# A graph layer on one core: SyncE brings the last column of ten chunks row by row, one more pair is made by TensorE, and VectorE's step is rearranged

## The chip, the cores and the metric

The kernel runs on one core of one Trainium2 chip. A core has a matrix engine (TensorE, PE in the profile), a vector engine (VectorE, DVE), an activation engine (ScalarE, ACT), a general engine (GpSimd, POOL) and a queue engine (SyncE, SP). Each works through its own list of instructions in order and waits for others by semaphores. The metric is the device time in microseconds of one execution, lower is better.

## The reference

100,000 edges, sorted by their target `dst`, send messages to 6,250 nodes; all rows have 96 floats.

```
ea = edge_attr @ W_edge.T + b_edge
msg = relu(x[src] + ea)
aggr = segment_sum(msg, dst, num_segments=6250)
h = (1.0 + eps) * x + aggr
h = relu(h @ W1.T + b1)
return layernorm(x + (h @ W2.T + b2))
```

The costly part is `x[src]`: 100,000 rows of `x`, of 384 bytes each, picked by indices that are known only at run time.

## The kernel before

**Chunks.** The edges are cut into 98 chunks. Chunks 0 to 96 hold 1,024 edges, as 128 partitions with 8 columns (K = 8), edge e of a chunk at partition e // 8 and column e % 8; chunk 97 (LAST) holds 672, as 112 with 6 columns. Six slots (SLOTS) hold the inputs of six chunks, so GpSimd may run ahead of the rest.

**GpSimd** gathers `x[src]`: one indirect transfer for each column of a chunk (L302), 128 rows of x into `x_src`. It waits for the chunk's indices and for the slot to be free, which it is when VectorE has added chunk t - 6.

**SyncE** loads each chunk's indices (`load_src`), then targets and edge attributes (`load_rest`). In iteration u of its loop it waits until chunk u is gathered, loads the indices of chunk u + 6, waits until TensorE has turned chunk u and VectorE has taken its targets, and loads the rest of chunk u + 6 (L278 to L286).

**TensorE** does, in step t: turn the attributes of chunk t (L720, `tp`), project them (L733, `ep`), and sum the messages of chunk t - 1 into a window of 96 nodes with the one-hot of the targets (L765, `win_ps`). Every second step it does two matmuls for a tile of 128 nodes: `hidden` (L774) and `output` (L781).

**Pairs.** For 32 of the chunks (PAIRS, at 3, 6, 9 and so on to 96) TensorE makes the last two columns (TAKEN) of `x[src]` itself, and GpSimd gathers only six. x is kept in SBUF as three bf16 pieces for each of its 49 tiles of 128 rows; VectorE makes one-hots of the two columns' indices for each tile (`make_hots`, L512), and TensorE multiplies them with the pieces (`sum_hots`, L755, 98 matmuls a pair), summed in `side_ps`. The 49 tiles of a pair are spread in equal parts over the chunks since the pair before: one part of a step's matmuls follows the turning (`after_turn`), one the projection (`after_project`). A pair begins with `take_side` (VectorE, L496, copies the two columns of indices), `widen_side` (TensorE, L741) and `offset_side` (VectorE, L501), and ends with `join_side` (VectorE, L518).

**VectorE** in step t, in this order: `take_side` of the pair that begins; `take_dst` and `make_onehot` of chunk t (L557, L563); `norm` of a node tile; one-hots of the part after the projection; `add_chunk(t)`, which waits for the gather of chunk t and writes `msg` (L534); `offset_side`; one-hots of the part after the next turning; `join_side`; `add_window` of chunk t - 1 (L570), which waits for TensorE's window; `residual` of a node tile.

**ScalarE** in step t: `root` of a node tile (L365), two copies of the turned attributes (L343), two relus of chunk t - 1 (L352), `store` (L371), `hidden`.

The order within each engine is that in which the functions `one_window` are written. There is a second branch (`all_windows`) for targets that are spread widely, which these inputs don't take.

Of the kernel before, what the change touches and what calls it, by code (L numbers as in the profile page):

```python
# [6 lines left out]
I32 = mybir.dt.int32  # L7
# [6 lines left out]
P = 128  # L14
K = 8
# [3 lines left out]
TAKEN = 2  # L19
PAIRS = 32  # L20
PIECES = 3
BATCH = 7
LN_EPS = 1e-5


def build_gnn(nc, x, src, dst, edge_attr, w_edge, b_edge, eps, w1, b1, w2, b2, out):
# [28 lines left out]

    FIRST_PAIR = 3
    paired = [FIRST_PAIR + (i * (LAST - 1 - FIRST_PAIR)) // (PAIRS - 1) for i in range(PAIRS)]
    pair_of = {t: i for i, t in enumerate(paired)}
# [5 lines left out]
    for i, c in enumerate(paired):  # L64
# [3 lines left out]
        for n in range(parts):  # L68
            (after_project if n % 2 else after_turn)[begin + n // 2] = (i, cut[n], cut[n + 1])

    def shape_of(t):

        return (PL, KL) if t == LAST else (P, K)

    def pooled(t):

        return KL if t == LAST else (K - TAKEN if t in pair_of else K)

# [22 lines left out]
    def tile_rows(j):  # L101

        return P if j < XT else XREST

    def summed_by(j):

        return min(2 * j + 3, CHUNKS)

    with ExitStack() as ctx:
# [11 lines left out]
        attr = [sb(f"attr{s}", [P, K, F]) for s in range(SLOTS)]  # L121
        x_src = sb("x_src", [P, SLOTS, K, F])
        side_f = sb("side_f", [P, TAKEN])
        side_off = [sb(f"side_off{m}", [P, TAKEN, P], I16) for m in range(2)]
# [63 lines left out]
        gathered = [sem(f"gathered{s}") for s in range(SLOTS)]  # L188
        last_gathered = sem("last_gathered")
        rows_loaded = [sem(f"rows_loaded{j}") for j in range(3)]  # L190
        weight_loaded = [sem(f"weight_loaded{j}") for j in range(3)]
        bias_loaded = [sem(f"bias_loaded{j}") for j in range(3)]
        x_loaded = [sem(f"x_loaded{j}") for j in range(PARTS + 1)]
        eps_loaded = sem("eps_loaded")
        stored = [sem(f"stored{m}") for m in range(2)]

# [22 lines left out]
        projected = sem("projected")  # L219
        added = sem("added")  # L220
        relued = sem("relued")
        dst_taken = sem("dst_taken")
# [27 lines left out]
        def _(sp):  # L250
# [7 lines left out]
            def load_rest(t):  # L258
# [7 lines left out]
                             ).then_inc(attr_loaded[s], 16)  # L266

            load_src(0)
# [4 lines left out]
            load_rest(1)  # L273
            for j in range(PARTS):
                sp.wait_ge(x_loaded[j], 16)
            for t in range(2, SLOTS):
                load_rest(t)
            for t in range(SLOTS, CHUNKS):  # L278
# [7 lines left out]
                load_rest(t)  # L286

        @block.gpsimd
# [19 lines left out]
        def _(act):  # L308
# [59 lines left out]
            def store(j):  # L368
                n, m = tile_rows(j), j % 2
                act.wait_ge(y_ready, j + 1)  # L370
                act.dma_start(out[j * P:j * P + n, :], y[m][0:n, :]).then_inc(stored[m], 16)  # L371

            def one_window(t):
                j, before = node_of(t), node_of(t - 1)
                if t == CHUNKS:
                    before = None
                if before is not None:
                    root(before)
                if t < CHUNKS:
                    copy_half(t, 0)  # L380
                    copy_half(t, 1)
                if t >= 1:
                    relu_half(t - 1, 0)
                    relu_half(t - 1, 1)
# [40 lines left out]
        def _(dve):  # L425
# [103 lines left out]
            def add_half(t, h):  # L529

                pc, kc = shape_of(t)
                k0, k1 = h * HALF, min(kc, h * HALF + HALF)
                dve.wait_ge(projected, 2 * t + h + 1)
                nc.vector.tensor_tensor(msg[t % 2][0:pc, k0:k1, :],  # L534
                                        ep[h][0:pc, 0:(k1 - k0) * F].rearrange("p (k f) -> p k f", f=F),
# [65 lines left out]
            def one_window(t):  # L601
# [3 lines left out]
                if t >= 1:  # L605
                    node = dve.value_load(chunk_base_i[0:1, t - 1:t], min_val=0, max_val=TAIL)  # L606
                if begun is not None:
                    take_side(begun)
                if t < CHUNKS:
# [5 lines left out]
                if before is not None and t < CHUNKS:  # L615
                    norm(before)
                if t in after_project:
                    make_hots(after_project[t])
                if t < LAST:
                    add_chunk(t, 1)  # L620
                if begun is not None:
# [5 lines left out]
                if t >= 1:  # L627
                    dve.wait_ge(window_summed, t)
                    if t >= 2:
                        dve.wait_ge(window_added, t - 1)  # L630
                    add_window(node)
                if j is not None:
                    residual(j)
                if t >= LAST:
                    norm(j)
                if t == LAST:
                    add_chunk(t, 1)

            def all_windows(t):

                begun = begun_at(t)
                if begun is not None:
                    take_side(begun)
                if t in after_project:
                    make_hots(after_project[t])
                if t < CHUNKS:
                    add_chunk(t, NB)
# [229 lines left out]
```

## Time and profile before

| | us |
|---|---|
| median of 3 runs | 925.93 (925.61 to 926.59) |
| the profiled execution | 924.65 |
| its span, first to last instruction | 922.8 |
| GpSimd: first gather issued, last one begun | 2.76, 903.44 |
| TensorE busy in the span | 831.8 (90%) |
| VectorE, ScalarE busy | 601.5, 223.7 |

Everything below is measured from the start of the span. The name ahead of an L number is the engine; a q behind it (SPq, ACTq, DVEq) is its instruction queue: there the issue of a transfer or a register instruction shows its own duration. A transfer's time to landing is not in that duration.

### The profile page before, as it was taken

Reading aid. Unit: us, or ns where it says so; the run is one execution under the profiler, and the core shown is the slowest. Engines: PE = TensorE matmul, PEld = TensorE weight load, DVE = VectorE, ACT = ScalarE, POOL = GpSimd, SP = SyncE. Lnnn points to the kernel's source line nnn. Section 1 sums busy time; section 2 is a strip of 40 time slices with the busy share of each in tenths; the row PEclk is TensorE's granted clock in tenths of the full one; section 3 lists DMA queues with packets and bytes.
Section 4 is the critical chain, followed back from the end, with each engine's and each line's share of the span. In section 5 each row is a group of like instructions: output and inputs, shape, how many; then the busy total and the mean of one; then the engine's idle time right before and its main releaser. Section 6 shows DMA issues by size and latency. Waiting matters only on the chain.

```text
span 922.8 us, 21040 instructions
## 1 busy us (share of the span) xinstructions
PE 831.8 (90%) x7362; PEld 739.7 (80%) x7362; DVE 601.5 (65%) x2489; ACT 223.7 (24%) x505; POOL 683.8 (74%) x726
## 2 busy tenths in 40 slices
PE   1499999999999999999998999999999999989984
PEld 1388889888888888988887887777888877878873
DVE  6956666767766666776665666665665666666642
ACT  1313222222221222222221222122222121222221
POOL 7777777777777777777777777777777777777771
PEclk9799999999999999999999999999999999999995
DMA  9233434333333333333333333333333333333210
GB/s 230 70 92 94 96 77 99 94 79 97 94 79 97 96 87 87 96 81 94 94 78 79 96 83 91 95 79 80 95 93 79 96 79 91 82 96 79 55 41 19
DMA packets 79388, 81.23 MB, mean 88 GB/s; under 512 B 55166, under 2 KB 55166, under 8 KB 79280
## 3 DMA queue, kind: packets, MB, share of 16 engines
q0 software_dynamic: 22976, 35.30, 17.9%
q1 hardware_dynamic: 42288, 39.22, 15.2%
q10 hardware_dynamic: 14016, 5.32, 2.4%
q8 instruction: 62, 1.02, 0.5%
q14 instruction: 46, 0.38, 0.1%
HBM read 77.37 MB, written 2.40 MB: 86 GB/s over the span
## 4 chain that ended last, share of the span: by engine, by line
POOL 46%; PE 31%; issue 16%; DVE 4%; DMA 1%; DVEq 1%; ACT 0%; POOLq 0%; ACTq 0%
POOL x_src L302 46%; PE side_ps L755 15%; PE ep L733 7%; PE win_ps L765 5%; PE tp L720 2%; DVE left L460 1%; DVE left L456 1%; DMA x_rows<-in_x 1%; PE win_ps L741 1%; PE node_ps L774 0%; DVE pieces L458 0%; DVEq L606 0%; DVE pieces L462 0%; PE node_ps L781 0%; DVE pieces L454 0%
## 5 line engine op out<-in xcount | busy, mean ns | idle before, releaser
L302 POOL DMA_INDIRECT x_src<-in_x,src_idx x718 | 683.1, 951 | 219.9 <-issue 217.6
L755 PE MATMUL side_ps<-pieces,hots 128*128 128x288 bf16 (+1 forms) x3136 | 417.0, 286 | 0.0
L755 PEld LDWEIGHTS side_ps<-pieces,hots 128*128 128x128 bf16 (+1 forms) x3136 | 307.2, 98 | 71.0 <-DVE hots L512 0.2
L512 DVE TENSOR_SCALAR hots<-side_off 128x256 bf16<-128x256 int16 (+1 forms) x1568 | 254.4, 249 | 1.1
L534 DVE TENSOR_TENSOR msg<-ep,x_src 128x384 f32<-128x384 f32 x196 | 103.1, 551 | 149.5 <-DMA x_src<-in_x,src_idx 116.4
L733 PE MATMUL ep<-w_edge_t,attr_t 97*128 97x96 f32 x1564 | 189.2, 274 | 4.6 <-ACT attr_t L343 4.6
L733 PEld LDWEIGHTS ep<-w_edge_t,attr_t 97*128 97x128 f32 x1564 | 184.5, 193 | 7.5 <-ACT attr_t L343 5.1
L343 ACT ACTIVATE attr_t<-tp 96x512 f32<-96x512 f32 x196 | 104.4, 581 | 322.7 <-PE tp L720 322.7
L765 PE MATMUL win_ps<-onehot,msg 128*96 128x96 f32 x1564 | 151.7, 251 | 26.1 <-DVE side_off L501 23.3
L765 PEld LDWEIGHTS win_ps<-onehot,msg 128*96 128x96 f32 x1564 | 145.7, 167 | 32.5 <-issue 27.5
L720 PE MATMUL tp<-ident,attr 128*96 128x128 f32 (+1 forms) x782 | 102.3, 274 | 4.0 <-issue 4.0
L563 DVE TENSOR_TENSOR onehot<-node_ps,dst_rel 128x768 f32<-128x768 f32 x98 | 93.6, 955 | 10.1
L352 ACT ACTIVATE msg<-msg 128x384 f32<-128x384 f32 x196 | 90.8, 515 | 1.1 <-DVE msg L534 1.1
L720 PEld LDWEIGHTS tp<-ident,attr 128*96 128x96 f32 (+1 forms) x782 | 86.7, 129 | 4.5 <-issue 4.4
L570 DVE TENSOR_TENSOR sums_t<-sums_t,win_ps 96x96 f32 x98 | 24.3, 248 | 91.0 <-PE win_ps L765 90.7
L365 ACT ACTIVATE std<-mean_var,ln_eps 128x1 f32<-128x1 f32 (+1 forms) x49 | 14.4, 294 | 213.7 <-DVE mean_var L588 201.3
L359 ACT ACTIVATE hid_t<-node_ps,b_col 96x128 f32<-96x128 f32 (+1 forms) x49 | 17.8, 362 | 135.2 <-PE node_ps L774 132.0
L557 DVE TENSOR_SCALAR dst_rel<-dst_idx,chunk_base 128x8 f32<-128x8 int32 x98 | 24.9, 254 | 28.8 <-issue 28.8
L741 PE MATMUL win_ps<-ident,side_f 128*128 128x128 f32 x64 | 13.2, 288 | 25.3 <-DVE side_f L496 25.3
L741 PEld LDWEIGHTS win_ps<-ident,side_f 128*128 128x128 f32 x64 | 6.2, 137 | 32.3 <-issue 25.9
L694 PE MATMUL tp<-ident,x_rows 128*96 128x128 f32 x48 | 10.2, 380 | 18.8 <-ACT sums_t L334 9.5
L518 DVE TENSOR_REDUCE x_src<-side_ps 128x192 f32<-128x576 f32 x32 | 24.0, 749 | 1.0 <-PE side_ps L755 0.3
(59 smaller groups left out, 202.8 us busy)
## 6 DMA issues: line engine op xcount, KB each, us to landing
attr<-in_edge_attr SPq DMA_DIRECT2D x97, 384.0 KB
x_src<-in_x,src_idx POOLq DMA_INDIRECT x718, 2.5
x_rows<-in_x ACTq DMA_DIRECT2D x4, 576.0 KB, 9.2
out<-y ACTq DMA_DIRECT2D x48, 48.0 KB
src_idx<-in_src SPq DMA_DIRECT2D x97, 4.0 KB
dst_idx<-in_dst SPq DMA_DIRECT2D x97, 4.0 KB
dst_rows<-in_dst ACTq DMA_DIRECT2D x1, 384.0 KB, 6.8
attr<-in_edge_attr SPq DMA_DIRECT2D x1, 252.0 KB
```

What stands on the lines that cost most here:

```text
L302: nc.gpsimd.indirect_dma_start(out=x_src[0:pc, s, k, :], out_offset=None, in_=x, in_offset=bass.IndirectOffsetOnAxis(ap=src_idx[s][0:pc, k ...
L343: nc.scalar.activation(attr_t[h][0:F, :].rearrange("f (k p) -> f k p", p=P)[:, 0:n, 0:pc], tp[h][0:F, :].rearrange("f (k p) -> f k p", p=P ...
L352: nc.scalar.activation(half, half, ACT.Relu).then_inc(relued, 1)
L512: nc.vector.tensor_scalar(hots[0:at, b, :, :], side_off[i % 2][0:at, :, :], float(P * b), None, ALU.is_equal).then_inc(hot_made, 1)
L534: nc.vector.tensor_tensor(msg[t % 2][0:pc, k0:k1, :], ep[h][0:pc, 0:(k1 - k0) * F].rearrange("p (k f) -> p k f", f=F), x_src[0:pc, t % SLO ...
L557: nc.vector.tensor_scalar(to[0:pc, 0:kc], dst_idx[t % SLOTS][0:pc, 0:kc], base[0:pc, :], None, ALU.subtract).then_inc(dst_taken, 1)
L563: nc.vector.tensor_tensor(onehot[m][0:pc, 0:kc, :], col_f[0:pc, 0:W].unsqueeze(1).to_broadcast([pc, kc, W]), dst_rel[m][0:pc, 0:kc].unsque ...
L720: last = nc.tensor.transpose(tp[h][0:F, c:c + pc], attr[t % SLOTS][0:pc, k, :], ident[0:pc, 0:pc])
L733: last = nc.tensor.matmul(ep[h][0:pc, n * F:n * F + F], attr_t[h][:, n * P:n * P + pc], w_edge_t[:], start=True, stop=True)
L741: last = nc.tensor.transpose(side_src[:, c * P:c * P + P], side_f[:, c:c + 1].to_broadcast([P, P]), ident[:])
L755: last = nc.tensor.matmul(side_ps[:, c, 0:PIECES * F], hots[0:at, b, c, :], pieces[0:at, b, :, :], start=(b == 0), stop=(b == XT))
L765: last = nc.tensor.matmul(win, msg[t % 2][0:pc, k, :], hot[0:pc, k, :], start=(k == 0), stop=(k == kc - 1))
```

## The change

Three things are done. First, for ten chunks (`rowed`: 9, 18, 29, 37, 46, 56, 65, 73, 82, 93) GpSimd gathers seven columns, and the last column comes by SyncE: a strided load brings the column's 128 indices as one row (`load_row_src`), a register load reads 16 of them at a time (ROWS_READ), and each row of x is then a transfer of its own of 384 bytes into `x_row` (`load_rows`). SyncE issues 48 rows ahead of its loop and 14 at the end of each iteration until all 1,280 are issued, in iteration 87. VectorE adds that column in an instruction of its own. Second, there are 33 pairs, which end at chunk 92 and not 96; they begin with 3, 5, 8, 11, 14, 16, so that 7 of the gaps between them are 2 chunks and 25 are 3. Third, the steps of VectorE and ScalarE are rearranged, and the last store is split: 96 rows by ScalarE, 10 by SyncE.

```diff
-PAIRS = 32
+PAIRS = 33
+ROW_TILES = 10
+ROWS_FIRST = 48
+ROWS_EACH = 14
+ROWS_READ = 16
...
-    FIRST_PAIR = 3
+    FIRST_PAIR, LAST_PAIR = 3, LAST - 5
...
+    for q in range(ROW_TILES):
+        c = SLOTS + (P * (q + 1) - ROWS_FIRST) // ROWS_EACH - 2
+        while c in pair_of:
+            c += 1
+        rowed.append(c)
...
+            def load_rows(low, high):
+
+                for e in range(low, min(high, ROW_TILES * P)):
+                    q, p = e // P, e % P
+                    if p == 0:
+                        sp.wait_ge(row_src_loaded[q % 2], 16 * (q // 2 + 1))
+                        if q >= 2:
+                            sp.wait_ge(added, 2 * rowed[q - 2] + 2)
+                    if p % ROWS_READ == 0:
+                        _, rows[:] = nc.values_load_multi_w_load_instructions(
+                            row_src[q % 2][0:1, p:p + ROWS_READ], engines=[mybir.EngineType.SP],
+                            min_val=0, max_val=N - 1,
+                            skip_runtime_bounds_check_because="every source is a row of x")
+                    sp.dma_start(x_row[q % 2][p:p + 1, :], x[bass.ds(rows[p % ROWS_READ], 1), :]
+                                 ).then_inc(row_loaded[q % 2], 16)
+                    if p == P - 1 and q + 2 < ROW_TILES:
+                        load_row_src(q + 2)
...
                 load_rest(t)
+                load_rows(ROWS_FIRST + u * ROWS_EACH, ROWS_FIRST + u * ROWS_EACH + ROWS_EACH)
+            sp.wait_ge(y_ready, TILES)
+            sp.dma_start(out[XT * P + SPREAD:N, :], y[XT % 2][SPREAD:XREST, :]).then_inc(end_stored, 16)
...
-                if before is not None:
-                    root(before)
                 if t < CHUNKS:
                     copy_half(t, 0)
                     copy_half(t, 1)
+                if before is not None:
+                    root(before)
...
+                if h == 1 and t in row_tile_of:
+                    k1 = K - 1
+                    m = row_tile_of[t] % 2
+                    dve.wait_ge(row_loaded[m], 16 * P * (row_tile_of[t] // 2 + 1))
+                    nc.vector.tensor_tensor(msg[t % 2][:, k1, :], ep[h][:, (k1 - k0) * F:HALF * F], x_row[m][:],
+                                            ALU.add).then_inc(row_added, 1)
+                    dve.wait_ge(row_added, row_tile_of[t] + 1)
...
-                if begun is not None:
-                    take_side(begun)
+                if t in after_project:
+                    make_hots(after_project[t])
...
-                if t in after_project:
-                    make_hots(after_project[t])
-                if t < LAST:
-                    add_chunk(t, 1)
+                if begun_at(t + 1) is not None:
+                    take_side(begun_at(t + 1))
...
                     add_window(node)
+                if t < CHUNKS:
+                    add_chunk(t, 1)
                 if j is not None:
                     residual(j)
                 if t >= LAST:
                     norm(j)
-                if t == LAST:
-                    add_chunk(t, 1)
```

**VectorE.** Step 1, in which `hots` are the one-hots of a pair, `dst_rel` and `onehot` those of the targets, `msg` the add of the chunk, and `sums_t` the window. Before:

```order
L606 TENSOR_LOAD chunk_base_i
L606 ISA x2
L557 TENSOR_SCALAR dst_rel<-dst_idx,chunk_base 128x8
L563 TENSOR_TENSOR onehot<-node_ps,dst_rel 128x768
L512 TENSOR_SCALAR hots<-side_off 128x256 x8
L534 TENSOR_TENSOR msg<-ep,x_src 128x384 x2
L512 TENSOR_SCALAR hots<-side_off 128x256 x8
L570 ISA
L570 TENSOR_TENSOR sums_t<-sums_t,win_ps 96x96
```

After, with `side_f` the copy of the next pair's indices:

```order
L676 TENSOR_LOAD chunk_base_i
L676 ISA x2
L575 TENSOR_SCALAR hots<-side_off 128x256 x8
L627 TENSOR_SCALAR dst_rel<-dst_idx,chunk_base 128x8
L633 TENSOR_TENSOR onehot<-node_ps,dst_rel 128x768
L559 CAST side_f<-src_idx 128x2
L575 TENSOR_SCALAR hots<-side_off 128x256 x8
L640 ISA
L640 TENSOR_TENSOR sums_t<-sums_t,win_ps 96x96
L604 TENSOR_TENSOR msg<-ep,x_src 128x384 x2
```

The add of the chunk moved from the middle of the step to behind the window, the one-hots moved to its head, and the indices of the next pair are copied one step earlier than before, where the copy opened the step after this one.

**SyncE.** The start of its loop. Before, the loads of one iteration are followed by those of the next:

```order
L254 DMA src_idx<-in_src 128x8
L261 DMA dst_idx<-in_dst 128x8
L264 DMA attr<-in_edge_attr 128x768
L254 DMA src_idx<-in_src 128x8
L261 DMA dst_idx<-in_dst 128x8
```

After, `row_src` is the row of indices from which 16 registers are loaded, ISA is the register arithmetic of one row's address:

```order
L281 DMA src_idx<-in_src 128x8
L288 DMA dst_idx<-in_dst 128x8
L291 DMA attr<-in_edge_attr 128x768
L314 TENSOR_LOAD row_src
L318 ISA
L318 DMA x_row<-in_x 1x96
```

The last two rows come 14 times in each iteration; the next chunk's `src_idx` stands behind them.

## Rows read from the trace of the kernel before

**Rows 1.** Waits of the whole kernel: engine line, releaser, us, times, longest

```profile
DVE msg L534 <- DMA x_src<-in_x,src_idx: 116.4, 43, 4.5
POOL x_src L302 <- DVE msg L534: 0.9, 3, 0.3
```

**Rows 2.** Chain that ended last: shares, and pieces (start us, us, what)

```profile
POOL 46%; PE 31%; issue 16%; DVE 4%; DMA 1%; DVEq 1%; ACT 0%; POOLq 0%; ACTq 0%
...
51.49 0.87 PE tp L720 x8
...
334.16 1.96 PE side_ps L755 x16
```

**Rows 3.** Timeline of POOL, the first and the last gather (start us, us)

```profile
2.76 1.11 POOL L302 DMA_INDIRECT x_src<-in_x,src_idx  x1 [1.38 <-DMA src_idx<-in_src]
...
903.44 0.93 POOL L302 DMA_INDIRECT x_src<-in_x,src_idx  x1 [0.31 <-issue]
```

**Rows 4.** Busy time of PE from 340 us on; its turning matmuls in 100:400

```profile
340.00:905.00 565.00, 523.36 (x4684) 1.00 0.35 84
...
L720 PE MATMUL tp<-ident,attr 128*96 128x128 f32 x280 | 36.3, 273 | 0.0
```

**Rows 5.** Waits of PE in 100:400 us, then in 450:880 us

```profile
PE win_ps L741 <- DVE side_f L496: 7.7, 12, 1.0
...
PE win_ps L765 <- DVE side_off L501: 23.3, 15, 2.0
```

**Rows 6.** Timeline of one step in the early stretch (start us, us, [idle before])

```profile
178.95 1.04 PE L720 MATMUL tp<-ident,attr 128*96 128x128 f32 x8
179.25 0.25 DVE L570 TENSOR_TENSOR sums_t<-sums_t,win_ps 96x96 f32 x1 [1.59 <-PE win_ps L765]
...
179.91 0.23 DVE L557 TENSOR_SCALAR dst_rel<-dst_idx,chunk_base 128x8 f32<-128x8 int32 x1 [0.41 <-issue]
...
180.25 0.96 DVE L563 TENSOR_TENSOR onehot<-node_ps,dst_rel 128x768 f32<-128x768 f32 x1
...
181.12 1.26 DVE L512 TENSOR_SCALAR hots<-side_off 128x256 bf16<-128x256 int16 x8
...
183.54 0.39 PE L774 MATMUL node_ps<-sums_t,w_t 96*96 96x128 f32 x2
...
183.74 0.56 DVE L534 TENSOR_TENSOR msg<-ep,x_src 128x384 f32<-128x384 f32 x1 [0.24 <-issue]
```

**Rows 7.** Register instructions of VectorE's queue (ns min/median/max, start us)

```profile
L606 DVEq TENSOR_LOAD <-chunk_base_i x98: 298/304/317, 49.6 to 909.9; - x98
...
L570 DVEq FUSED_REGOPS  x98: 52/52/52, 59.4 to 913.3; - x98
```

**Rows 8.** Transfers issued by ScalarE's and SyncE's queues (start us, us)

```profile
17.75 0.27 ACTq L327 DMA_DIRECT2D w_t<-in_L_gnn_b  x1
...
18.05 0.32 ACTq L328 DMA_DIRECT2D b_col<-in_L_gnn_b  x1
...
21.51 0.43 SPq L254 DMA_DIRECT2D src_idx<-in_src  x1
44.69 0.33 SPq L261 DMA_DIRECT2D dst_idx<-in_dst  x1
...
505.99 0.33 SPq L254 DMA_DIRECT2D src_idx<-in_src  x1
...
506.84 0.43 SPq L264 DMA_DIRECT2D attr<-in_edge_attr  x1
```

**Rows 9.** Timeline of the end (start us, us, what, [idle before])

```profile
898.54 1.02 DVE L534 TENSOR_TENSOR msg<-ep,x_src 128x384 f32<-128x384 f32 x2 [4.54 <-DMA x_src<-in_x,src_idx]
...
901.21 2.56 PE L733 MATMUL ep<-w_edge_t,attr_t 97*112 97x96 f32 x12 [4.39 <-ACT attr_t L343]
...
910.46 0.78 ACT L352 ACTIVATE msg<-msg 112x384 f32<-112x384 f32 x2 [1.06 <-DVE msg L534]
...
917.22 0.49 ACTq L371 DMA_DIRECT2D out<-y  x1
```

More of the change, by code:

```diff
@@ L53, in build_gnn @@
     assert STEP * (CHUNKS - 1) <= N
-    FIRST_PAIR = 3
-    paired = [FIRST_PAIR + (i * (LAST - 1 - FIRST_PAIR)) // (PAIRS - 1) for i in range(PAIRS)]
+    FIRST_PAIR, LAST_PAIR = 3, LAST - 5
+    paired = [FIRST_PAIR + (i * (LAST_PAIR - FIRST_PAIR)) // (PAIRS - 1) for i in range(PAIRS)]
     pair_of = {t: i for i, t in enumerate(paired)}
@@ L69, in build_gnn @@
             (after_project if n % 2 else after_turn)[begin + n // 2] = (i, cut[n], cut[n + 1])
+    rowed = []
+    for q in range(ROW_TILES):
[3 more added lines that the diff above has]
+        rowed.append(c)
+    row_tile_of = {t: q for q, t in enumerate(rowed)}
+    assert len(row_tile_of) == ROW_TILES and max(rowed) < LAST
     def shape_of(t):
@@ L75, in pooled @@
     def pooled(t):
-        return KL if t == LAST else (K - TAKEN if t in pair_of else K)
+        if t == LAST:
+            return KL
+        return K - TAKEN if t in pair_of else (K - 1 if t in row_tile_of else K)
     def uses(t):
@@ L103, in tile_rows @@
         return P if j < XT else XREST
+    SPREAD = XREST - XREST % 16
     def summed_by(j):
@@ L122, in build_gnn @@
         x_src = sb("x_src", [P, SLOTS, K, F])
+        row_src = [sb(f"row_src{m}", [1, P], I32) for m in range(2)]
+        x_row = [sb(f"x_row{m}", [P, F]) for m in range(2)]
         side_f = sb("side_f", [P, TAKEN])
@@ L189, in build_gnn @@
         last_gathered = sem("last_gathered")
+        row_src_loaded = [sem(f"row_src_loaded{m}") for m in range(2)]
+        row_loaded = [sem(f"row_loaded{m}") for m in range(2)]
         rows_loaded = [sem(f"rows_loaded{j}") for j in range(3)]
@@ L194, in build_gnn @@
         eps_loaded = sem("eps_loaded")
+        end_stored = sem("end_stored")
+        sp_steps = sem("sp_steps")
         stored = [sem(f"stored{m}") for m in range(2)]
@@ L220, in build_gnn @@
         added = sem("added")
+        row_added = sem("row_added")
         relued = sem("relued")
@@ L266, in load_rest, with load_row_src @@
                              ).then_inc(attr_loaded[s], 16)
+            def load_row_src(q):
+                first = rowed[q] * CHUNK + K - 1
+                with nc.allow_non_contiguous_dma(reason="a column of a chunk's sources as one row"):
+                    sp.dma_start(row_src[q % 2][:],
+                                 src[first:rowed[q] * CHUNK + CHUNK:K].rearrange("(a e) -> a e", a=1)
+                                 ).then_inc(row_src_loaded[q % 2], 16)
+            rows = []
+            def load_rows(low, high):
[14 more added lines that the diff above has]
+                        load_row_src(q + 2)
             load_src(0)
@@ L273, in _ @@
             load_rest(1)
+            for q in range(2):
+                load_row_src(q)
             for j in range(PARTS):
@@ L277, in _ @@
                 load_rest(t)
+            load_rows(0, ROWS_FIRST)
             for t in range(SLOTS, CHUNKS):
@@ L286, in _ @@
                 load_rest(t)
+                load_rows(ROWS_FIRST + u * ROWS_EACH, ROWS_FIRST + u * ROWS_EACH + ROWS_EACH)
+            sp.wait_ge(y_ready, TILES)
+            sp.dma_start(out[XT * P + SPREAD:N, :], y[XT % 2][SPREAD:XREST, :]).then_inc(end_stored, 16)
+            sp.wait_ge(end_stored, 16)
+            sp.sem_inc(sp_steps, 1)
         @block.gpsimd
@@ L635, in one_window @@
                     norm(j)
-                if t == LAST:
-                    add_chunk(t, 1)
             def all_windows(t):
                 begun = begun_at(t)
-                if begun is not None:
-                    take_side(begun)
                 if t in after_project:
                     make_hots(after_project[t])
+                if begun_at(t + 1) is not None:
+                    take_side(begun_at(t + 1))
                 if t < CHUNKS:
```

2 lines of the change are left out of this document (1 added, 1 removed).

## The prediction, made before the changed kernel ran

> **What bounds the kernel now.** First the waits of the whole kernel: GpSimd waits for a free slot 0.9 us in all, so it issues gathers from one end to the other, while VectorE waits 116.4 us for gathers to land [rows 1]. Then the chain that ended last: it lies on TensorE up to about 336 us and then passes to GpSimd's gathers, which hold 46% of the span [rows 2]. Two engines are close to the limit, then. GpSimd issues 718 gathers between 2.76 and 903.44 us, (903.44 - 2.76) / 717 = 1.256 us each [rows 3]. TensorE starts 40 us later and catches up: in 100 to 400 us it turns 35 chunks (280 matmuls of 8 a chunk), 300 / 35 = 8.57 us a step, where GpSimd needs 718 x 1.256 / 98 = 9.20. After 340 us TensorE is idle 565 - 523 = 42 us [rows 4]. So fewer gathers pay directly, if TensorE can take the work and SyncE can bring the rows.
>
> **Gathers.** 776 columns of the full chunks, less 66 for pairs and 10 for rows, plus 6, is 706: 12 fewer, 12 x 1.256 = 15.1 us off GpSimd. All of it lies on the path of the end. The transfers of single rows share the DMA engines with the gathers; bounds for what a gather then costs are 0 and 1% (9 us), and I take 0, since the gather's pace in the early stretch is the same beside heavy attribute loads as late.
>
> **TensorE.** A 33rd pair is 98 matmuls; 16 take 1.96 us [rows 2], so 0.1225 each. Before, 98 / 3 = 32.7 a step or 4.00 us; now 98 x 32 / 89 = 35.2 or 4.32, 0.31 more. In 100 to 400 us the only wait of TensorE is for the copied indices of a pair, 7.7 us, 0.22 a step [rows 5]; the copy now stands a step earlier, and this wait goes. The step becomes 8.57 - 0.22 + 0.31 = 8.66 us, against 706 x 1.256 / 98 = 9.05 of GpSimd. Step 1 begins at 51.49 [rows 2], so step 93 at 51.5 + 92 x 8.66 = 848, and the four steps from there have no one-hots (8.66 - 4.32 = 4.34 each): step 97 could begin at 866. What it needs, chunk 96, is gathered with the 700th gather, at 2.76 + 699 x 1.256 = 881, and about 2.5 us later can be added. TensorE thus has some 18 to 20 us to spare, 0.2 us a step. Of the 23.3 us that it waited late for `side_off` [rows 5] all should go, as the offsets no longer stand behind the add that waits for a gather; they were slack and are worth nothing by themselves.
>
> **VectorE's new order** must not eat that spare. After the window come two adds, then the register load, eight one-hots, targets and target one-hots, for which `hidden` waits (L774). By the step [rows 6]: window done 179.50, adds 1.12 to 180.62, register load 0.41 to 181.03, one-hots 1.26 to 182.29, targets 0.3, target one-hots 0.96 to 183.6. TensorE came to `hidden` at 183.54: late by about 0.1 us in every second step, 0.05 a step. In the gaps of two chunks both sides have 12 tiles for 8, and TensorE's tile (0.245 us) is dearer than VectorE's (1.26 / 8 = 0.16), so these have more air. Bounds 0 and 0.3 us a step; I take 0.05. The ten row columns add ten instructions of 0.25 us on VectorE, which waits for gathers anyway.
>
> **SyncE** is the part that the trace does not show. One row is an address computed in registers and a transfer issued. The register instruction takes 0.05 us [rows 7]; ScalarE issues its one-row loads 0.30 us apart (17.75 to 18.05), SyncE's own of 128 partitions take 0.43 [rows 8]. With 0.04 us between instructions a row costs between 0.39 and 0.56 us; I take 0.43, as the transfer is like the small ones: 14 rows 6.0 us. The three loads of a chunk take 506.84 + 0.43 - 505.99 = 1.28 us [rows 8], with waits 1.35. The register load comes 77 times in 88 iterations. A single one takes 0.30 us [rows 7]; for 16 the bounds are 0.30, if it costs as one, and 16 x 0.30 = 4.9; I take 0.6. The iteration is 6.0 + 1.35 + 0.875 x 0.6 = 7.9 us, with ends at 7.1 and 13.4. The 48 rows ahead of the loop take 21 to 29 us from 21.51 on, in a stretch in which SyncE waited until 44.69 before [rows 8]: they are hidden.
>
> What iteration length hurts? Each pair's indices are copied in the step that is two before the end of the pair before it, so the copy for chunk 92 is in step 87 and needs what iteration 86 loads. That stands at 46 + 86 S + 2 us. Step 97 may begin at 885 at the latest; less 4 x 4.34 and 6 x 8.66 it leaves 816 for step 87, with the copy some 4 us in. So S may be 772 / 86 = 9.0 us. At 7.9 SyncE keeps pace and waits for TensorE and VectorE as before.
>
> The Trainium skill, Runtime: NRT & Kernel Launch, section Instruction fetch mechanics, puts a register load at about 200 ns a register even in bulk, which speaks against this change: an estimate by it is 0.30 + 15 x 0.2 = 3.3 us for 16, an iteration of 10.2 us and a time of about 1013. The trace has single loads only, at 304 ns, and can't confirm it.
>
> **The end.** ScalarE's `root` stood ahead of the copies and held the last projection back until 901.21, 4.39 us idle [rows 9]; the add that frees its bank was issued at 898.54 and half done by 899.1. With the copies first, the last two windows come 1 to 2 us earlier; ScalarE's last relu (910.46) follows, though still behind `store`. I take 1.5 us. The last store, issued at 917.22, has 106 rows and lands by the end of the span, 5.6 us later; split into 96 and 10 it should spread better over the engines; bounds 0 and 2, I take 0.9. The add of chunk 97 ahead of `norm` is worth nothing, for the relu waits for ScalarE's store.
>
> **The sum**, against the profiled span: 922.8 - 15.1 - 1.5 - 0.9 = 905.3 us. The median of the runs shown lies 925.93 - 922.8 = 3.1 us above that span (the profiled execution's own time is 924.65), so 908.4.
>
> **Rivals.**
>
> SyncE becomes the bound. Its place is the 14 rows and the register load in each iteration; indices then come late, first to the side copy, and VectorE and TensorE stand behind it in order. It loses from S = 9.0 on and makes the kernel slower than before from about 9.2, since 17.5 / 86 = 0.2. With rows at 0.43 that is a register load of 2.1 us for 16. If a batch costs half of 16 single loads, 2.4 us, S is 9.45 and the time 908 + 86 x 0.45 = 947; if it costs all 4.9, S is 11.6 and the time about 1135. Rows at 0.56 with a load of 0.6 give S = 9.7 and 970. For it: nothing in the trace bounds the batch. Against: each piece taken at the nearest row leaves 1.1 us an iteration. Chance 0.28.
>
> TensorE becomes the bound, because VectorE's one-hots or the copies come later than I reckon in the new order. Free up to 0.2 us a step, then 92 us for each microsecond: at 0.35 it is 922, at 0.45 over 930. For it: the step that I worked out is already late by 0.1. Against: VectorE is busy only 65% and the side copies leave a real gain of 0.22. Chance 0.07, mostly between 910 and 924.
>
> The gathers grow dearer beside 1,280 more transfers, or the change takes gathers away and GpSimd is not sped up: at 0.5% it is 913, at 1% 917. Chance 0.05.
>
> **How the numbers follow.** The forecast, 905 to 912 us, has 0.60; 908.4 is the time. A measurement of this kernel tells 0.2%, 1.9 us, from no change. Faster: 0.60, of TensorE's case 0.05, all of the gathers' 0.05, and 0.02 of SyncE's, where it is just over its limit: 0.72. Within 0.2%: 0.01 each of TensorE's and SyncE's case, 0.02. Slower: the rest, 0.25 of SyncE's and 0.01 of TensorE's, 0.26. The range starts at 901 (a larger gain at the end, as much as 3 us more) and ends at 945, which takes in SyncE just over its limit and leaves outside 0.16 for a far slower register load or row and 0.02 below.
>
> **What would show it.** Right: 706 gathers 1.256 us apart with GpSimd never waiting for indices, the last one begun near 888.5; SyncE's iteration under 8.6 us with waits in it; the register load of 16 under 1.9 us; no wait of TensorE for `side_f`; the chain passing from TensorE to GpSimd late, about chunk 70 to 80. Wrong: VectorE or GpSimd waiting for `src_idx` or `x_row`, SyncE without idle time through the loop, or TensorE the chain to the end.

## The result, and the profile after

| | before | after |
|---|---|---|
| median (lowest to highest) of 6 runs each, us | 925.67 (924.82 to 926.59) | 919.96 (917.12 to 922.77) |
| ratio after / before, 95% interval | | 0.9937 (0.9913 to 0.9960) |
| profiled execution, its span, us | 924.65, 922.8 | 917.12, 915.2 |
| first gather issued, last one begun, us | 2.76, 903.44 | 2.77, 897.94 |
| gathers, mean spacing | 718, 1.256 us | 706, 1.270 us |

The kernel became 0.6% faster, 5.7 us where 17.3 were forecast. The page of the changed kernel: the span, the busy times, the chain that ended last by engine, and the group of the gathers.

```profile
span 915.2 us, 25240 instructions
...
PE 850.9 (93%) x7462; PEld 762.4 (83%) x7462; DVE 599.0 (65%) x2551; ACT 230.8 (25%) x505; POOL 681.8 (74%) x714
...
PE 64%; POOL 23%; issue 8%; DVE 3%; DMA 1%; ACT 0%; POOLq 0%; ACTq 0%; DVEq 0%
...
L365 POOL DMA_INDIRECT x_src<-in_x,src_idx x706 | 681.1, 965 | 216.4 <-issue 210.7
```

The same group on the page of before:

```profile
L302 POOL DMA_INDIRECT x_src<-in_x,src_idx x718 | 683.1, 951 | 219.9 <-issue 217.6
```

These two lines are the ones to stop at. Twelve gathers are gone, yet the gathers' busy time is nearly what 718 took before (683.1 us, 951 ns each): each has become 14 ns dearer in the mean. The idle time ahead of them, 216.4 / 706 = 0.307 us each, is what it was (219.9 / 718 = 0.306). So the spacing grew by the gather itself: 705 x 0.0135 = 9.5 us. The last gather began at 897.94 and not near 888.5, which is the same 9.5 us, and nearly the whole miss of this execution (span 915.2 against 905.3). It is the fastest of the six; the median, 919.96, lies 11.6 above the 908.4 that was forecast.

Now the waits of the whole kernel, of GpSimd, of VectorE for gathers and of TensorE for the copied indices [rows 1, 5]:

```profile
DVE msg L604 <- DMA x_src<-in_x,src_idx: 29.7, 17, 3.8
...
PE win_ps L809 <- DVE side_f L559: 4.6, 1, 4.6
...
POOL x_src L365 <- DVE msg L604: 3.4, 11, 0.3
...
POOL x_src L365 <- DMA src_idx<-in_src: 2.3, 4, 1.4
```

GpSimd waits for nothing longer than 1.4 us in the whole run, so its end is the sum of its gathers. VectorE's wait for gathers fell from 116.4 to 29.7 us; I read this as TensorE being now nearly as slow as the gathers, and it is no gain. TensorE's one wait of 4.6 us for the copied indices stands at 38.12 us, ahead of the loop, where before had one of 4.9 too. The chain of waits names TensorE until 613.12 and gathers from here on:

```profile
613.12 1.37 PE win_ps L833 x16
...
616.20 0.94 POOL x_src L365
```

That handover is less sharp than it looks. The gather at 616.20 stands 0.31 us behind the one before it in the timeline, the common gap; the add of `msg` only happened to end in that gap. What is sure is that VectorE is by then one to two chunks behind the gathers, and that it waits for them from 665 us on, with one such wait before, at 595.

How the 14 ns are made up is seen only below the mean. First the line's own durations (min/median/max in ns), then a stretch of the timeline (start, duration, engine and line) in which two gathers follow each other:

```profile
L365 POOL DMA_INDIRECT x_src<-in_x,src_idx x706: 922/944/2199, 2.8 to 897.9; - x177
```

```profile
163.14 1.01 DVE L604 TENSOR_TENSOR msg<-ep,x_src 128x384 f32<-128x384 f32 x2
...
163.72 2.18 POOL L365 DMA_INDIRECT x_src<-in_x,src_idx  x1 [0.30 <-issue]
164.08 1.70 DVE L575 TENSOR_SCALAR hots<-side_off 128x256 bf16<-128x256 int16 x12
...
165.70 0.22 DVE L627 TENSOR_SCALAR dst_rel<-dst_idx,chunk_base 128x8 f32<-128x8 int32 x1
...
166.20 0.94 POOL L365 DMA_INDIRECT x_src<-in_x,src_idx  x1 [0.30 <-issue]
```

The median gather is 944 ns; one here and there is far longer. The one at 163.72 spans the whole burst of twelve one-hots that VectorE issues directly behind the add, and ends (165.90) 0.12 us after the burst (165.78). I call a gather **held** when it takes 1.06 us or more after 45 us, and count what it takes above 944 ns. (Up to 45 us each of the two kernels has ten longer ones, 2.3 us in all.) Before, 4 gathers were held, 1.8 us in all; now 21, 11.6 us in all. The difference, 9.8 us, is the miss of this execution. Of the 21, 17 end 0.12 us after a burst of one-hots and 4 end 0.81 us after one. And 15 of the 21 lie over a burst that follows directly upon the add and stands ahead of the targets (`dst_rel`), a place that the old order of VectorE did not have.

SyncE, the part that was forecast without a trace of it, in its own durations (ns min/median/max, count), and the transfers of two iterations:

```profile
L318 SPq FUSED_REGOPS  x1280: 37/37/47, 23.9 to 816.3; - x183
L318 SPq MOVE x_row<-in_x x1280: 29/29/38, 24.0 to 816.4; - x183
L318 SPq DMA_DIRECT2D x_row<-in_x x1280: 224/228/321, 24.0 to 816.4; - x183
...
L314 SPq TENSOR_LOAD <-row_src x80: 1135/1226/1412, 22.7 to 806.5; - x80
```

```profile
500.71 0.37 SPq L281 DMA_DIRECT2D src_idx<-in_src  x1
...
502.27 6.97 SPq L318 DMA_DIRECT2D x_row<-in_x  x14
509.33 0.37 SPq L281 DMA_DIRECT2D src_idx<-in_src  x1
...
518.65 0.37 SPq L281 DMA_DIRECT2D src_idx<-in_src  x1
```

A row costs (6.97 - 1.23) / 14 = 0.41 us, a register load of 16 takes 1.23, and an iteration is 8.6 and 9.3 us here, 8.8 in the mean. Of these 8.8, only 0.2 are waits (14.6 us between 46 and 809). In the stretch that bounds TensorE, TensorE is busy without a gap (us, then busy time and count of PE, PEld, DVE, ACT, POOL; then granted clock, DMA share, GB/s):

```profile
200.00:600.00 400.00, 400.00 (x3621) 360.63 (x3620) 279.44 (x1230) 104.99 (x235) 303.32 (x318) 1.00 0.37 91
600.00:850.00 250.00, 241.35 (x2144) 215.14 (x2143) 161.77 (x700) 62.94 (x140) 189.63 (x199) 0.99 0.36 88
```

Finally the end [rows 9]:

```profile
893.78 2.53 PE L801 MATMUL ep<-w_edge_t,attr_t 97*112 97x96 f32 x12 [3.08 <-DVE msg L604]
...
897.94 0.93 POOL L365 DMA_INDIRECT x_src<-in_x,src_idx  x1 [0.31 <-issue]
...
902.83 0.78 ACT L415 ACTIVATE msg<-msg 112x384 f32<-112x384 f32 x2 [0.98 <-DVE y L668]
...
909.59 0.31 SPq L347 DMA_DIRECT2D out<-y  x1
909.59 0.35 ACTq L434 DMA_DIRECT2D out<-y  x1
```

The last projection no longer waits 4.39 us for ScalarE but 3.08 for VectorE's add, and stands ahead of the last gather. From the last gather's start to the end of the span it was 922.8 - 903.44 = 19.4 us; now 915.2 - 897.94 = 17.3.

### The profile page after: what moved, and what is told of

Same layout as the page of the kernel before. It is cut to its first block, busy times and chain, and to the rows that moved or that the text cites. A ratio compares the mean times of both kernels' runs of the same rounds, so it can differ in the third digit from the quotient of the medians.

```text
span 915.2 us, 25240 instructions
## 1 busy us (share of the span) xinstructions
PE 850.9 (93%) x7462; PEld 762.4 (83%) x7462; DVE 599.0 (65%) x2551; ACT 230.8 (25%) x505; POOL 681.8 (74%) x714
## 4 chain that ended last, share of the span: by engine, by line
PE 64%; POOL 23%; issue 8%; DVE 3%; DMA 1%; ACT 0%; POOLq 0%; ACTq 0%; DVEq 0%
PE side_ps L823 32%; POOL x_src L365 23%; PE ep L801 13%; PE win_ps L833 10%; PE tp L788 6%; PE node_ps L842 1%; PE node_ps L849 1%; DVE left L523 1%; DVE left L519 1%; DMA x_rows<-in_x 1%; PE win_ps L809 1%; DVE pieces L521 0%; DVE pieces L525 0%; DVE pieces L517 0%; DMA x_src<-in_x,src_idx 0%
## 5 line engine op out<-in xcount | busy, mean ns | idle before, releaser
L365 POOL DMA_INDIRECT x_src<-in_x,src_idx x706 | 681.1, 965 | 216.4 <-issue 210.7
L823 PE MATMUL side_ps<-pieces,hots 128*128 128x288 bf16 (+1 forms) x3234 | 429.0, 287 | 2.8 <-DVE hots L575 2.7
L823 PEld LDWEIGHTS side_ps<-pieces,hots 128*128 128x128 bf16 (+1 forms) x3234 | 316.9, 98 | 78.2 <-DVE hots L575 3.3
L575 DVE TENSOR_SCALAR hots<-side_off 128x256 bf16<-128x256 int16 (+1 forms) x1617 | 258.5, 246 | 26.6 <-PE side_ps L823 22.9
L801 PE MATMUL ep<-w_edge_t,attr_t 97*128 97x96 f32 x1564 | 194.2, 279 | 15.6 <-DVE msg L604 15.5
L801 PEld LDWEIGHTS ep<-w_edge_t,attr_t 97*128 97x128 f32 x1564 | 188.7, 197 | 19.8 <-issue 15.6
L833 PE MATMUL win_ps<-onehot,msg 128*96 128x96 f32 x1564 | 155.6, 255 | 2.8 <-ACT msg L415 2.7
L833 PEld LDWEIGHTS win_ps<-onehot,msg 128*96 128x96 f32 x1564 | 150.7, 171 | 5.8 <-ACT msg L415 3.2
L604 DVE TENSOR_TENSOR msg<-ep,x_src 128x384 f32<-128x384 f32 x196 | 99.3, 541 | 32.4 <-DMA x_src<-in_x,src_idx 29.7
L762 PEld LDWEIGHTS tp<-ident,x_rows 128*96 128x96 f32 x48 | 6.7, 163 | 22.7 <-ACT sums_t L397 13.4
L842 PE MATMUL node_ps<-sums_t,w_t 96*96 96x128 f32 (+1 forms) x98 | 20.3, 290 | 3.7 <-issue 2.7
## 6 DMA issues: line engine op xcount, KB each, us to landing
x_rows<-in_x ACTq DMA_DIRECT2D x4, 576.0 KB, 10.6
```

The source lines that it names most:

```text
L365: nc.gpsimd.indirect_dma_start(out=x_src[0:pc, s, k, :], out_offset=None, in_=x, in_offset=bass.IndirectOffsetOnAxis(ap=src_idx[s][0:pc, k ...
L575: nc.vector.tensor_scalar(hots[0:at, b, :, :], side_off[i % 2][0:at, :, :], float(P * b), None, ALU.is_equal).then_inc(hot_made, 1)
L604: nc.vector.tensor_tensor(msg[t % 2][0:pc, k0:k1, :], ep[h][0:pc, 0:(k1 - k0) * F].rearrange("p (k f) -> p k f", f=F), x_src[0:pc, t % SLO ...
L801: last = nc.tensor.matmul(ep[h][0:pc, n * F:n * F + F], attr_t[h][:, n * P:n * P + pc], w_edge_t[:], start=True, stop=True)
L823: last = nc.tensor.matmul(side_ps[:, c, 0:PIECES * F], hots[0:at, b, c, :], pieces[0:at, b, :, :], start=(b == 0), stop=(b == XT))
L833: last = nc.tensor.matmul(win, msg[t % 2][0:pc, k, :], hot[0:pc, k, :], start=(k == 0), stop=(k == kc - 1))
```

## The experiments

Two theories stood for the dearer gathers. ROWS: 1,280 single-row transfers take the DMA engines' time, as the prediction's third rival has it. ORDER: VectorE's new order puts its one-hots where they hold gathers. All times are medians, and each ratio is against the kernel before run on the same chip in the same rounds (926.55, 927.00 or 925.39 us). The runs c1 to c4 were on another chip than the other experiments, so where two runs of different rounds are compared, their ratios tell more than their medians; that of after is 0.9937. Held gathers are counted in the one profiled execution of each kernel, so a count is a sample of one; where a text below says "after", its 919.96 us are meant.

### Part by part

**a1_no_rows.** After, without single rows: the ten columns are gathered again (716 gathers), and SyncE issues no rows.

```diff
-ROW_TILES = 10
+ROW_TILES = 0
...
```

> The changed kernel without the ten row columns: GpSimd gathers them again, 716 gathers; 33 pairs and the new order of VectorE and ScalarE stay. In the changed kernel a gather takes 965 ns in the mean and they are 1.270 us apart, against 951 ns and 1.256 before. Theory ORDER (VectorE's one-hots, as the new order places them, hold gathers up): still about 965 ns and 1.270 us, the last gather begun at 2.8 + 715 x 1.270 = 911 us, a time of about 931 us. Theory ROWS (the 1,280 small transfers of SyncE hold them up): 951 ns and 1.256, the last one begun at 901, about 921 us.

Measured: 932.74 us, 1.0079 (1.0053 to 1.0105), slower than the kernel before with two gathers fewer. Its gathers:

```profile
L365 POOL DMA_INDIRECT x_src<-in_x,src_idx x716 | 693.0, 968 | 219.3 <-issue 216.7
```

968 ns without a single row transfer, 26 held with 13.8 us. The rows are not what makes gathers dear, and ROWS falls.

**a2_old_order.** After, with VectorE's `one_window` as before.

```diff
-                if t in after_project:
-                    make_hots(after_project[t])
+                if begun is not None:
+                    take_side(begun)
...
-                if begun_at(t + 1) is not None:
-                    take_side(begun_at(t + 1))
+                if t in after_project:
+                    make_hots(after_project[t])
+                if t < LAST:
+                    add_chunk(t, 1)
...
-                if t < CHUNKS:
-                    add_chunk(t, 1)
...
```

> The changed kernel with VectorE's step in its old order (add in the middle, one-hots behind it, indices of a pair copied at the head of the next step); rows, 33 pairs, ScalarE's order and the split store stay. ORDER: gathers at 951 ns, 1.256 us apart, the last begun at 888; with TensorE at 8.57 + 0.31 = 8.9 us a step it is just at its limit, so 909 to 915 us. ROWS: gathers as in the changed kernel, 965 ns and 1.270, 919 us or more.

Measured: 909.73 us, 0.9828 (0.9800 to 0.9856), 10 us faster than after. 955 ns a gather, 9 held with 4.0 us, spacing 1.260. The waits and the chain by engine:

```profile
PE win_ps L811 <- DVE side_f L559: 24.8, 33, 5.0
```

```profile
PE 84%; DVE 7%; issue 3%; DVEq 2%; POOL 1%; DMA 1%; ACT 0%; POOLq 0%; ACTq 0%
```

The wait for copied indices, which the new order removes, is back with 24.8 us, and TensorE is now the chain. Still the old order wins: it loses some of TensorE's spare and keeps GpSimd at its pace.

**b1_new_order.** The mirror image: before, with only VectorE's order taken from the change.

> The kernel before with VectorE's new order alone: 718 gathers, 32 pairs, no rows, ScalarE and the stores as before. ORDER: 965 ns and 1.270 us, last begun at 2.8 + 717 x 1.270 = 913, about 934 us. ROWS or LONG BURSTS: 951 ns and 1.256, last begun at 903, 924 to 926 us, no change.

Measured: 935.39 us, 1.0087 (1.0057 to 1.0116).

```profile
L302 POOL DMA_INDIRECT x_src<-in_x,src_idx x718 | 693.8, 966 | 219.7 <-issue 217.3
```

718 gathers at 966 ns, 21 held with 12.3 us, 1.271 apart; the last began at 914.04, 10.6 us after that of before. The order alone costs 8 us here by the ratio and 10 on the changed kernel (a2), with intervals that are clear of zero on both.

**a3_pairs32.** After with 32 pairs that end at chunk 96 again (708 gathers), so that no gap has bursts of 12 one-hots.

```diff
-PAIRS = 33
+PAIRS = 32
...
-    FIRST_PAIR, LAST_PAIR = 3, LAST - 5
+    FIRST_PAIR, LAST_PAIR = 3, LAST - 1
```

> The changed kernel with 32 pairs that end at chunk 96, all gaps 3 chunks, so that no burst of one-hots is longer than 9; 708 gathers. Theory LONG BURSTS (the 12 and 13 one-hots of a gap of two chunks hold the gathers): 951 ns, 1.256 us, last begun at 891, about 911 us. ORDER and ROWS: 965 ns, 1.270, last begun at 901, about 921 us.

Measured: 917.84 us, 0.9904 (0.9877 to 0.9931), 963 ns, 16 held with 9.2 us. That lies between what the two theories gave (911 and 921). The bursts of 12 have at most a small part in it: two gathers more and yet 3 us less than after by the ratios, though the intervals overlap. They are not the cause, as bursts of 8 and 9 one-hots, the longest here and in b1, hold gathers too.

### The mechanism

**c1_broken_bursts.** After with a 128x1 memset behind every third one-hot of a burst; nothing else moves, and the one-hots stay where they are.

```diff
...
+                    if (b - low) % 3 == 2:
+                        nc.vector.memset(spacer[:, b:b + 1], 0.0)
```

> The changed kernel, its new order kept, with a small memset of VectorE (128x1, 0.06 us) behind every third one-hot of a pair, about 530 in all. In the changed kernel 21 gathers behind 45 us take over 1.06 us, up to 2.2, and most end together with the burst of one-hots that overlaps them. Theory BURST (a gather is held as long as VectorE runs one-hots back to back, and gets on in the first gap): gathers over 1.06 us become shorter, none over 1.5, their excess falls from 11.6 us to under 5; 911 to 914 us, if the 30 us of VectorE's memsets stay off the path. Rival PLACE (what matters is only where the one-hots stand): excess stays near 11 us, 919 us or more.

Measured: 906.64 us (906.32 to 906.68), 0.9779 (0.9762 to 0.9795): work was added, and the kernel is 13.3 us faster than after, 14.6 by the ratios. That is more than the 911 to 914 us that I expected. The group, the line's durations, and the same place in the timeline:

```profile
L366 POOL DMA_INDIRECT x_src<-in_x,src_idx x706 | 670.4, 950 | 216.4 <-issue 211.3
```

```profile
L366 POOL DMA_INDIRECT x_src<-in_x,src_idx x706: 922/944/1313, 2.8 to 887.2; - x177
```

```profile
163.72 1.01 DVE L607 TENSOR_TENSOR msg<-ep,x_src 128x384 f32<-128x384 f32 x2
...
164.66 0.68 DVE L576 TENSOR_SCALAR hots<-side_off 128x256 bf16<-128x256 int16 x4
164.66 0.95 POOL L366 DMA_INDIRECT x_src<-in_x,src_idx  x1 [0.30 <-issue]
165.14 0.06 DVE L579 MEMSET spacer<- 128x1 f32 x1
165.26 0.61 DVE L576 TENSOR_SCALAR hots<-side_off 128x256 bf16<-128x256 int16 x3
...
887.20 0.93 POOL L366 DMA_INDIRECT x_src<-in_x,src_idx  x1 [0.31 <-issue]
```

The gather at 164.66 starts with the same burst and takes 0.95 us. One gather of 1.31 us and one of 1.06 are all that is left of 21, together 0.5 us above the median. The last gather starts at 887.20, 10.7 us earlier than in after, and the held time fell by 11.1: nearly one for one. The span, 904.9, is 0.4 us from the 905.3 of the sum. The four runs lie within 0.36 us of each other, the six of after within 5.65. This suggests that the holds also made executions differ, but it isn't shown: in e1 below the profiled execution has no held gather, and the runs still spread over 2.5 us.

**c2_targets_first.** The add stays last in the step; targets and their one-hots now stand ahead of the burst that followed it.

```diff
-                if t in after_project:
-                    make_hots(after_project[t])
                 if t < CHUNKS:
                     take_dst(t, chunk_base[:, t:t + 1], dst_rel[t % 2])
...
+                if t in after_project:
+                    make_hots(after_project[t])
```

> The changed kernel with the targets and their one-hots (L627, L633) ahead of the pair's one-hots at the head of VectorE's step; the add stays last, so it no longer stands directly ahead of a burst. In the changed kernel 15 of the 21 held gathers lie in a burst between an add and the targets. PLACE (a burst directly behind the add holds gathers): 4 to 9 held, excess 2 to 4 us, gathers 1.258 apart, 909 to 911 us. Rival LATE ADD (any order with the add at the step's end does it): some 20 held, 918 to 920 us.

Measured: 913.84 us (910.73 to 916.27), 0.9856 (0.9827 to 0.9885), 959 ns, 17 held with 7.6 us. Neither theory had this: the time lies between the two, and the count is near that of the rival.

**c4_gap_ahead.** After with three memsets between the add and the burst behind it.

```diff
...
                 if t in after_project:
+                    for c in range(3):
+                        nc.vector.memset(spacer[:, c:c + 1], 0.0)
                     make_hots(after_project[t])
```

> The changed kernel with three memsets of 128x1 of VectorE between the step's head and its one-hots, so some 0.2 us between the add and the burst, 98 times. PLACE: held gathers fall to under 10 and the time to 910 to 914 us. BURST: the bursts stay as long, so about 20 held gathers and 918 to 921 us.

Measured: 911.96 us (909.96 to 914.67), 0.9830 (0.9806 to 0.9854), 961 ns, 16 held with 8.5 us. The time is that of PLACE; the count is not. Where the holds lie explains it in part: only 4 of the 16 are over the burst that the memsets stand ahead of, where after had 15, and 12 are over other bursts, where after had 6. In this execution the gap thus seems to protect its own burst, and holds turn up elsewhere. The profiled execution is also the slowest of the four, that of after the fastest of six.

**c3_old_early_side.** The old order with nothing but the copy of the indices a step earlier, to see whether the new order held one useful edit.

> VectorE's old order, with the rows, the 33 pairs and ScalarE's order of the change, and only the copy of a pair's indices moved a step earlier. With the old order the chain lay on TensorE to the end (84%), which waited 24.8 us for the copies. If TensorE bounds that kernel, the copy gives it up to 20 us, the chain goes back to GpSimd and the time to 906 to 909; if GpSimd's last gather bounds it (begun at 891, the span ended 16.2 us later), nothing: 908 to 911 us.

Measured: 912.52 us, 0.9844 (0.9828 to 0.9861), 957 ns, 16 held with 6.1 us, 2.8 us slower than a2 by the medians and 1.5 by the ratios, whose intervals overlap. The wait for the copy did go (4.9 us in one piece is left, against 24.8, and that piece is the one ahead of the loop), but it bought nothing. Taken together: what stands between the add and a burst matters, but changing that alone frees a third of the held time in c2's profiled execution and a quarter in c4's (7.6 and 8.5 us are left of 11.6); by the ratios the two gained 7.5 and 9.9 us of the 14.6 that c1 gained. VectorE's old order has holds as well, 4 to 16 in the profiled executions of before, a2, b2 and c3, so where in time a burst falls on a gather plays a part that no run here separates. Only broken bursts free nearly all. Why a burst directly behind the add holds most often stays open.

### SyncE, the end, and what could be had

**d1_read2.** After with the register load taking 2 indices, so that SyncE issues 640 loads for 80.

```diff
-ROWS_READ = 16
+ROWS_READ = 2
```

> The changed kernel with registers loaded 2 at a time and not 16. The load of 16 took 1.23 us, a single one on VectorE 0.30, so about 0.06 a further register: 8 loads of 2 take some 2.9 to 3.5 us in place of 1.23, and SyncE's iteration goes from 8.4 to about 10. Theory of the prediction (SyncE bounds the kernel from 9.0 us an iteration on, then 86 us for each microsecond): 980 to 1010 us, SyncE without waits in its loop, VectorE or GpSimd waiting for indices. Rival (the six slots hide it): 919 to 925.

Measured: 1262.31 us, 1.3636 (1.3592 to 1.3681). The durations, the iteration and what then waits:

```profile
L314 SPq TENSOR_LOAD <-row_src x640: 635/730/908, 22.7 to 1199.1; - x160
```

```profile
502.74 0.37 SPq L281 DMA_DIRECT2D src_idx<-in_src  x1
...
515.64 0.37 SPq L281 DMA_DIRECT2D src_idx<-in_src  x1
...
528.33 0.37 SPq L281 DMA_DIRECT2D src_idx<-in_src  x1
```

```profile
DVE side_f L559 <- DMA src_idx<-in_src: 412.2, 31, 24.9
POOL x_src L365 <- DMA src_idx<-in_src: 325.2, 81, 7.4
```

I had expected 980 to 1010, since I took a load of 2 to be much cheaper than one of 16. It takes 0.73 us against 1.23, so a load is about 0.66 us and 0.036 for each register (0.50 / 14). The iteration is (528.33 - 502.74) / 2 = 12.8 us, and the prediction's rule, 86 us for each microsecond over 9.0, gives 908 + 86 x 3.8 = 1235, 2% under what was measured. So the limit of 9.0 us fits. The first victim is the side copy, as the first rival said. The mechanism of that rival is real; it lacked only its price.

**b2_end_only.** Before, with ScalarE's copies ahead of `root` and the last store split.

```diff
-                if before is not None:
-                    root(before)
                 if t < CHUNKS:
                     copy_half(t, 0)
                     copy_half(t, 1)
+                if before is not None:
+                    root(before)
...
+            sp.wait_ge(y_ready, TILES)
+            sp.dma_start(out[XT * P + SPREAD:N, :], y[XT % 2][SPREAD:XREST, :]).then_inc(end_stored, 16)
...
```

> The kernel before with only ScalarE's order of the change (copies ahead of root) and the split last store. My sum gave the two 1.5 and 0.9 us: 2.4 us less than before, about 924 against 926.5, the gathers unchanged at 951 ns. Rival: the order of ScalarE shifts where VectorE's bursts fall on the gathers and the difference is lost in that, 925 to 927.

Measured: 924.51 us (921.61 to 927.16), 0.9983 (0.9970 to 0.9997), some 1.6 us of gain by the ratio. In its profiled execution the last gather began at 907.56 and the span ended at 925.3, 17.7 us later, against 19.4 of before. That execution also had 13 held gathers (5.4 us) where before had 4, which hides the gain in its own span. Whether this order on ScalarE brings that on, or it is the scatter between executions, one profile can't tell.

**e1_before_broken.** Before with the memsets.

> The kernel before with only the memset behind every third one-hot. Before, 4 gathers were held, 1.8 us in excess of 944 ns in all. BURST: these go, and no more can be gained: 923 to 925 us against 926.5. Rival (the memsets speed gathers up in another way, for instance the 0.94 us of an undisturbed one): more than 3 us.

Measured: 921.40 us (919.95 to 922.43), 0.9952 (0.9934 to 0.9969), no held gather, 950 ns, the last one begun at 902.02. The gain is 4.0 us by the medians, more than the 3 us from which on I would have looked for another effect of the memsets. The last gather began 1.4 us earlier than before, about what its profiled execution had in holds (1.8), and the stretch behind it was 18.1 us (920.1 - 902.02) and not 19.4. So the memsets may do a little besides, or the median execution of before had more holds than the profiled one; one profile can't tell.

**e2_broken_34.** c1 with one more pair, 704 gathers.

```diff
-PAIRS = 33
+PAIRS = 34
```

> The changed kernel with broken bursts, 906.6 us, and one pair more: 34 pairs, 704 gathers. If GpSimd bounds it: 2 gathers of 1.254 us less, 904 us. If TensorE does (98 x 33 / 89 = 36.3 matmuls a step, 0.13 us more): the chain goes to TensorE at the end and the time to 906 to 912.

Measured: 904.07 us (903.75 to 904.40), 0.9768 (0.9745 to 0.9790), the lowest median of all, though its interval overlaps that of c1. Its chain by engine, and its last gather:

```profile
PE 90%; DVE 4%; POOL 2%; issue 2%; DMA 1%; ACT 0%; POOLq 0%; ACTq 0%; DVEq 0%
```

```profile
884.34 0.93 POOL L366 DMA_INDIRECT x_src<-in_x,src_idx  x1 [0.30 <-issue]
```

No gather is held. The time is what I expected if GpSimd bounds the kernel, but the chain is TensorE's almost to the end. The last chunks still wait for their gathers (VectorE 6.1 us, in 3 waits), so I read the two engines as level now.

## Why the prediction was right or wrong

The direction was right and the time lies in the wide range of 901 to 945 us, but outside the 905 to 912 to which I gave 0.60: two thirds of the expected gain did not come.

- **The step that failed** is in the part on gathers: "bounds for what a gather then costs are 0 and 1% (9 us), and I take 0". The term measured 1.1% or 9.5 us in the profiled execution. The size is that of my upper bound, but I tied it to the wrong cause, and my reason for 0 looked at the DMA engines alone. The row transfers cost nothing that shows: 968 ns a gather without them (a1), 965 with them. The cost came from VectorE's new order (a2 and b1, 10 and 8 us), which I had weighed only for what it does to TensorE. The third rival, "917" at 1%, had a number close to the result with a mechanism that the runs refute.
- **What I could have seen.** Behind 45 us the trace of before had four gathers over 1.06 us, each over a burst of one-hots. A mean of 951 ns beside a median of 944 is the sign. This is the one at 87.48, in the timeline of before:

```profile
87.48 1.59 POOL L302 DMA_INDIRECT x_src<-in_x,src_idx  x1 [0.30 <-issue]
87.65 1.30 DVE L512 TENSOR_SCALAR hots<-side_off 128x256 bf16<-128x256 int16 x9
```

- **Twelve gathers at 1.256 us, 15.1 us**: the price holds once nothing is held. In c1, with the change's 706 gathers, the last began at 887.20, 16.2 us earlier than before, at a spacing of 1.254. Some 1 us of that is luck: it comes from holds of before that the memsets removed too.
- **TensorE**: right. A step of 8.66 us was forecast. Between 451.71 and 563.25 the chain has thirteen steps, 8.58 each, and there is no gap in 200 to 600. The wait for `side_f` went, but for the one ahead of the loop. Broken bursts plus a 34th pair use up the spare (e2).
- **VectorE's order** for TensorE: right, as TensorE waits for `hots` 2.7 us in all (its weight loads 3.3) and for `side_off` not at all. The early copy of the indices removed its wait and gained nothing (c3), since the spare is TensorE's and not the end's.
- **SyncE**: rows at 0.43 us measured 0.41. The register load of 16, taken at 0.6, measured 1.23, twice that, and still under the 1.9 that the prediction allowed. An iteration of 7.9 us measured 8.8 in the mean, over the 8.6 that I named as a sign. Less 0.2 of waits, SyncE's own work is 8.6 us, which leaves 0.4 to the limit of 9.0 and not 1.1. The conclusion held, with less to spare than I thought.
- **The Trainium skill on register loads** (Runtime: NRT & Kernel Launch, section Instruction fetch mechanics): by its 200 ns a register the estimate was 3.3 us and 1013 in all. The page speaks of loads from HBM; these read `row_src` in SBUF, and the trace has 1.23 us for 16 and 0.73 for 2, 36 ns a further register. Here the measurement decides.
- **The end**: 2.4 us forecast, 2.1 measured in the two traces, 1.7 in b2's trace and 1.6 by its ratio. This stretch also differs between kernels with the same end (e1, which has neither edit, is 1.3 us under before), so the sum of the two is about right at best, and no run here shows each alone.
- **The chain's passing** to GpSimd "about chunk 70 to 80": at 616.2, chunk 67, in after, a little early, though the point is less sharp than the chain shows it; at 726.0, chunk 80, in c1. I put the early passing down to held gathers, which slow GpSimd.

## What to carry to other kernels

Where GpSimd's gathers bound a kernel, VectorE's order is part of their price: look at the distribution of the gathers' durations, not their mean, and lay the longest over VectorE's timeline. If they end where a burst of equal instructions ends, break the burst with a tiny instruction before moving work about. And when a change holds several edits, cost each against every engine that shares something with it, not only against the engine that it is meant for.

## What the runs showed of the hardware

A gather, which takes 944 ns on GpSimd, can be held until a run of back-to-back one-hots on VectorE ends: 2.18 us in place of 0.94 over twelve of them. This is rare. Only 21 of 706 were held, while some 340 gathers of that execution ran at least in part beside a burst. A memset of 0.06 us in every third place stops nearly all of it: 2 held gathers in c1, none in e1 and e2.

The Trainium skill, SBUF — State Buffer, section "Who interferes with whom", says that VectorE and GpSimd share a pair of SBUF ports as an exclusive lock, taken for a whole instruction by operations such as `tensor_scalar` in a two-port mode, and that a GpSimd transfer then stalls because its descriptors can't be written. The trace agrees in that most of the held gathers end with a burst, 0.12 us behind it in 17 of 21, and that the issue of SyncE's row transfers stayed at 228 ns, 321 at most. By a lock for each instruction alone a gather would move on after any one one-hot of some 0.15 us; here it is held over twelve. No run here changed the mode of the one-hots, so that this port lock is the cause is argued, not shown.

A register load of SyncE costs 0.73 us for 2 values and 1.23 for 16, so many values at once are cheap, some 36 ns each, and a row of 384 bytes from an address in a register costs 0.41 us of SyncE's time.
